# Index load issued from ScalarE's queue; last chunk of the attention with the score banks, a buffer of its own and another order

## Chip, cores and metric

One Trainium2 chip, one of its cores. The metric is the device time of one execution in microseconds (us), lower is better. The engines are TensorE (PE in the profile, PEld for its weight loads), VectorE (DVE), ScalarE (ACT), GpSimd (POOL) and SyncE (SP, which here only issues DMAs; "SPq" and "ACTq" rows are DMAs issued by SP and by ScalarE).

## What is computed

`x` is 4 x 2048 tokens of 512 features. The block is a gated cross attention and a gated, fake-quantised feed-forward block:

```python
x = x + tanh(g_xattn) * xattn(layernorm(x), ctx, mask, wq, bq, wk, bk, wv, bv, wo, bo)
x = x + tanh(g_ffn)   * ffn(layernorm(x), clip_x, clip_down, w_gate, w_up, w_down)

def xattn(q, k, v, ...):         # 16 heads of 32 features, 77 keys
    scores = (q@wq.T + bq) . (k@wk.T + bk) / sqrt(32), masked
    return softmax(scores) . (v@wv.T + bv) @ wo.T + bo

def ffn(x, ...):                 # 512 -> 1408 -> 512, int8 fake quantisation
    scale = sigmoid(clip_x) * max(abs(x)) / 127      # over the whole tensor
    xq = clip(round(x / scale), -128, 127) * scale
    h = quant(silu(xq @ q(w_gate).T) * (xq @ q(w_up).T))   # again one scale for all of it
    return h @ q(w_down).T
```

Both quantisations need a maximum over all tokens, so the kernel has three phases that can't overlap much: attention over all tokens, gate and up projections over all tokens, down projection.

## The kernel before

The attention works on 16 chunks of 512 tokens (`c` from 0 to 15; tile `j` is 128 tokens of a chunk). Each engine's program is written out by hand in its own block, and semaphores order the engines. Fp32 accuracy is had by splitting operands in two fp16 parts, high (written by ScalarE) and low (written by VectorE as the difference), and three products for each (`three`). Of a chunk: ScalarE and GpSimd do the first layernorm (`ln1_sums` to `norm1`, with `scale1` on GpSimd), TensorE transposes and makes queries, `scores(c, half)` makes the scores of half a tile in the `score` banks of PSUM, VectorE subtracts maxima (`s_sub` counts that), ScalarE takes exp, GpSimd normalises (`normalise`) and makes the low part of P (`p_low`), SP transposes both parts by DMA (`transpose_p`, landings in `pt_hi_in` and `pt_lo_in`), `values` multiplies P and V into the four `work` banks, `o_high`/`o_low` split the result, and `project` multiplies by the output weights. `bias(c)` on GpSimd adds the output bias to the residual `xs`, and `residual` on VectorE adds the projection to it (`x2_made`, four to a chunk). `mean2`, `deviations` (ScalarE, into `dv`) and `ln2_maxima` (VectorE) collect what the second layernorm needs. The steady `turn(c)` interleaves scores of chunk c with P times V and projection of chunk c-1.

The last chunk has nothing behind it. `last_turn(15)` ends with chunk 14's projection; then `last_values(half)` multiplies P and V for two tiles at a time, in two halves. Half 0 goes to the `work` banks, half 1 to the `score` banks, and after each half its two tiles are projected, both into `work`. ScalarE's program holds chunk 14's `mean2` and `deviations` and a wait for their maximum (`ln2_max`) before half 0 of the last chunk's `oT_hi`; the last chunk's deviations use the same `dv`. GpSimd's program runs `bias(15)` last. After that come the maximum over all tokens, the scale, and the first quantised chunk; the gate and up projections can't start before.

At the very start VectorE builds a row of indices, `iota`. SP writes it to DRAM (`iota_dram`), loads the key weights `swk`, waits for the write (`iota_out`), and reads the indices back as a column, one to a partition (`part`). From `iota` and `part` VectorE makes the identity matrix `ident`, without which TensorE can't transpose. SP then issues the context, the query weights and more. ScalarE's queue meanwhile issues six small loads (two biases, one element to a descriptor, and four scalars broadcast), counted by `small_in`, and then starts chunk 0's layernorm.

Of the kernel before, what the change touches and what calls it, by code (L numbers as in the profile page):

```python
# [94 lines left out]
def build(nc, x, ctx, mask, g_xattn, g_ffn, wq, bq, wk, bk, wv, bv, wo, bo, clip_x, clip_down,  # L95
          w_gate, w_up, w_down, out):
    stack = ExitStack()
    with stack:  # L98
# [8 lines left out]
        def place(at, *tensors):  # L107
# [51 lines left out]
        (xn, xs, maskb, bo_sb, ls1, ve1, y1, t1, r1, ls2, mx, rs, ri, r2, units, at) = place(  # L159
# [5 lines left out]
            ("r2", [P, 2, H], f32), ("units", [P, H], f32))  # L165
# [94 lines left out]

        def tiles_of(t, n):

            return slice(t, t + n) if isinstance(t, int) else bass.ds(t, n)
# [28 lines left out]
        def _(sp):  # L292
# [38 lines left out]
            sp.wait_ge(iota_out, 16)  # L331
            with nc.allow_non_contiguous_dma(reason="one index to a partition"):
                sp.dma_start(part[:, 0:1], iota_dram).then_inc(part_in, 16)
# [140 lines left out]
        def _(pool):  # L474
# [93 lines left out]
            c = CH - 1  # L568
            normalise(c, 0)
# [7 lines left out]
            bias(c)  # L577
# [19 lines left out]
        def _(pe):  # L597
# [154 lines left out]
            def last_values(half):  # L752

                c = CH - 1
                if half == 0:
                    pe.wait_ge(v_imaged, B * DB)
                    wait(pe, v_loaded, 16 * (c // CB))
                    pe.wait_ge(x2_made, 4 * c)
# [3 lines left out]
                products(range(G), (work, score)[half], slice(half * 2 * P, (half + 1) * 2 * P), slice(0, 2 * P))  # L762
# [22 lines left out]
            def project(c, j):  # L785
                for kb in range(DB):
                    if j == 0 or (c == CH - 1 and j == 2):
                        pe.wait_ge(o_lo, 4 * c + 2 * j + kb + 1)
                    last = three(work[:, j, :], oT_hi[:, j, kb, :], oT_lo[:, j, kb, :],
# [138 lines left out]
        def _(act):  # L928
# [139 lines left out]
            def last_turn(c):  # L1068
# [12 lines left out]
                mean2(c - 1)  # L1081
                deviations(c - 1, 0, 4)

            with nc.allow_non_contiguous_dma(reason="biases of 512 features, one to a partition"):
# [107 lines left out]
            act.wait_ge(ln2_max, c)  # L1192
            for half in range(2):
                tiles = slice(2 * half, 2 * half + 2)
                for g in range(G):
                    act.wait_ge(o_mm, 4 * c + 4 * half + g + 1)
                    nc_a.activation(oT_hi[:, tiles, g, :], by_tile((work, score)[half][:, g, :2 * P]),
                                    ACT.Copy, scale=O_UNIT).then_inc(o_hi, 1)
                for j in (2 * half, 2 * half + 1):
# [4 lines left out]
                    nc_a.activation(dv[:, j, :], x_of(c)[:, j, :], ACT.Square, bias=stat2[:, 0, t],  # L1204
# [50 lines left out]
        def _(dve):  # L1255
# [132 lines left out]
            def residual(c, j):  # L1388
# [6 lines left out]
                v.scalar_tensor_tensor(xt, work[:, j, :], gates[:, 0:1], xt, ALU.mult, ALU.add,  # L1395
# [53 lines left out]
            def last_turn(c):  # L1449
# [20 lines left out]
                ln2_maxima(c - 1)  # L1470
# [98 lines left out]
            def last_maximum(j):  # L1569
                dve.wait_ge(ln2_dev, 4 * c + j + 1)  # L1570
                v.tensor_reduce(stat2[:, 2, 4 * c + j:4 * c + j + 1], dv[:, j, :], AX.X, ALU.max).then_inc(ln2_max, 1)
# [166 lines left out]
```

## Time and profile before

| | |
|---|---|
| median of 3 runs | 1184.06 us (1182.77 to 1185.47) |
| profiled execution | 1185.24 us, of which its span 1183.4 us |
| granted TensorE clock, mean over the span | 0.979 |
| TensorE busy | 1100.7 us (93%) |
| VectorE busy | 911.7 us (77%) |
| ScalarE busy | 722.8 us (61%) |
| GpSimd busy | 535.3 us (45%) |
| DMA | 198.17 MB, mean 167 GB/s |

Busy times are sums over the whole span; a time written as 659.16 is us from the span's start in the profiled execution. That execution was 1.18 us above the median of the three timed runs and lay 1.84 us outside its span.

### The profile page before, as it was taken

The page shows a single profiled execution, that of the slowest core. Times are in us where ns is not written, and L with a number is a line of the kernel's source. Part 1 is how long each engine was busy: PE and PEld are TensorE (multiplying, and loading weights), DVE is VectorE, ACT ScalarE, POOL GpSimd, SP SyncE. Part 2 cuts the span into 40 slices and gives each one's busy share as a digit, 9 for nine tenths or more (in the row PEclk, how much of TensorE's full clock was granted, in tenths as well). Part 3 has the DMA queues.
Part 4 walks back from the last instruction along what each step waited for, and adds up shares of the span by engine and source line. Part 5 has one row for each costly group of instructions (what it writes and reads, how often), then busy time and mean ns, then how long its engine had stood idle before and what let it go on. Part 6 is the DMA issues. An engine that isn't in the chain of part 4 may idle for free. (4 is left out here: it accounts for less than half of the span.)

```text
span 1183.4 us, 17590 instructions
## 1 busy us (share of the span) xinstructions
PE 1100.7 (93%) x6473; PEld 547.1 (46%) x6473; DVE 911.7 (77%) x1348; ACT 722.8 (61%) x1154; POOL 535.3 (45%) x413
## 2 busy tenths in 40 slices
PE   4998999999999999999999769999999999799997
PEld 4554555545554455545554334434444444344443
DVE  4796788778877888877878469989999998656663
ACT  4667778787878878787775334454333333555551
POOL 2066897778877797778876500000000000022231
PEclk9999999999999999999999879999999999899999
DMA  8125655775557655675444536877766220799997
GB/s 272 56 45 140 151 114 144 183 176 115 129 154 185 152 119 150 154 178 125 95 93 111 118 138 207 304 243 245 223 249 223 71 71 18 278 293 312 312 244 107
DMA packets 248624, 198.17 MB, mean 167 GB/s; under 512 B 225624, under 2 KB 226137, under 8 KB 237146
## 3 DMA queue, kind: packets, MB, share of 16 engines
q1 hardware_dynamic: 242298, 180.26, 53.5%
q0 software_dynamic: 4608, 16.78, 7.8%
q8 instruction: 51, 0.84, 0.3%
q10 hardware_dynamic: 1632, 0.01, 0.1%
q14 instruction: 35, 0.29, 0.1%
HBM read 78.63 MB, written 64.25 MB: 121 GB/s over the span
## 5 line engine op out<-in xcount | busy, mean ns | idle before, releaser
L885 PE MATMUL work<-xqT,W_T 128*128 128x512 bf16 x1024 | 235.9, 382 | 5.9 <-DVE hs L1645 5.1
L1218 ACT ACTIVATE sil<-work,wsc 128x512 f32<-128x512 f32 x128 | 87.9, 687 | 123.8 <-PE work L885 122.6
L885 PEld LDWEIGHTS work<-xqT,W_T 128*128 128x128 bf16 x1024 | 97.4, 98 | 137.0 <-DVE hs L1645 14.0
L524 POOL TENSOR_TENSOR Pl<-Pr,Ph 128x1232 f16<-128x1232 f32 x64 | 155.1, 2435 | 5.3 <-ACT Ph L988 5.3
L918 PE MATMUL work<-Wd_T,hq 128*128 128x512 bf16 x704 | 154.2, 382 | 2.9 <-DVE hq L1700 2.9
L585 POOL PARTITION_ALL_REDUCE gmr<-gm x1 | 0.4, 354 | 326.5 <-DVE gm L1678 326.5
L517 POOL TENSOR_TENSOR Pr<-Pr,r 128x1232 f32<-128x1232 f32 x64 | 144.0, 2251 | 5.0
L1358 DVE TENSOR_REDUCE mx<-score 128x8 f32<-128x616 f32 x128 | 101.2, 791 | 30.9 <-PE score L735 30.8
L1645 DVE SCALAR_TENSOR_TENSOR hs<-work,wsc,sil 128x512 f32<-128x512 f32 x128 | 95.5, 747 | 33.3 <-ACT sil L1218 33.3
L510 POOL TENSOR_TENSOR fd<-Pr 128x624 f32<-128x624 f32 x45 | 68.3, 1517 | 98.2 <-ACT Pr L980 98.2
L1650 DVE TENSOR_REDUCE hmax<-hs 128x1 f32<-128x1024 f32 x96 | 108.6, 1131 | 3.3
L918 PEld LDWEIGHTS work<-Wd_T,hq 128*128 128x128 bf16 x704 | 69.3, 99 | 88.9 <-issue 7.3
L1363 DVE TENSOR_TENSOR Pr<-score,mx 128x616 f32<-128x616 f32 x128 | 102.4, 800 | 4.4
L600 PE MATMUL work<-WoT_hi,oT_hi 128*128 128x512 f16 x256 | 98.2, 384 | 5.0 <-DVE oT_lo L1577 5.0
L602 PE MATMUL work<-WoT_hi,oT_lo 128*128 128x512 f16 x256 | 98.0, 383 | 0.0
L601 PE MATMUL work<-WoT_lo,oT_hi 128*128 128x512 f16 x256 | 98.0, 383 | 0.0
L600 PE MATMUL work<-xnT_hi,WqT_hi 128*128 128x512 f16 x256 | 97.0, 379 | 0.6 <-ACT Vb L1096 0.5
L602 PE MATMUL work<-xnT_hi,WqT_lo 128*128 128x512 f16 x256 | 97.0, 379 | 0.0
L601 PE MATMUL work<-xnT_lo,WqT_hi 128*128 128x512 f16 x256 | 97.0, 379 | 0.0
L988 ACT ACTIVATE Ph<-Pr 128x1232 f16<-128x1232 f32 x64 | 78.3, 1224 | 27.0 <-POOL Pr L517 27.0
L885 PE MATMUL score<-xqT,W_T 128*128 128x512 bf16 x384 | 90.7, 379 | 0.0
L980 ACT ACTIVATE Pr<-Pr,qs 128x1232 f32<-128x1232 f32 x64 | 84.0, 1313 | 8.5 <-DVE Pr L1363 8.5
(207 smaller groups left out, 2188.2 us busy)
## 6 DMA issues: line engine op xcount, KB each, us to landing
h_dram<-hs SPq DMA_DIRECT2D x20, 1408.0 KB, 7.8
hl<-h_dram SPq DMA_DIRECT2D x15, 1408.0 KB, 12.2
xs<-in_x SPq DMA_DIRECT2D x16, 1024.0 KB, 4.9
out_x<-xs SPq DMA_DIRECT2D x16, 1024.0 KB, 5.8
x<-out_x SPq DMA_DIRECT2D x16, 1024.0 KB, 10.9
out_x<-y POOLq DMA_DIRECT2D x16, 512.0 KB, 11.7
out_x<-y_more POOLq DMA_DIRECT2D x16, 512.0 KB, 11.6
hl_more<-h_dram SPq DMA_DIRECT2D x5, 1408.0 KB, 11.4
```

What stands on the lines that cost most here:

```text
L517: nc.gpsimd.tensor_tensor(pr, pr, r2[:, j % 2, :].unsqueeze(2).to_broadcast([P, H, KEYS]), ALU.mult).then_inc(p_made, 1)
L524: nc.gpsimd.tensor_tensor(by_head(Pl[:, n, :H * KEYS], KEYS), by_head(Pr[:, j, :]), by_head(Ph[:, n, :H * KEYS], KEYS), ALU.subtract).then ...
L600: nc.tensor.matmul(psum, a_hi, b_hi, start=first, stop=False)
L601: nc.tensor.matmul(psum, a_hi, b_lo, start=False, stop=False)
L602: return nc.tensor.matmul(psum, a_lo, b_hi, start=False, stop=last)
L885: last = nc.tensor.matmul(psum, W_T[:, k, kb, it * P:(it + 1) * P], xqT[:, half, kb, :], start=(kb == 0), stop=(kb == DB - 1))
L918: last = nc.tensor.matmul(work[:, 2 * half + s, :], hq[:, half, it, s * P:(s + 1) * P], Wd_T[:, it, :], start=(it == 0), stop=(it == IB - 1))
L1218: nc_a.activation(sil[:, it % 2, :], gate, ACT.Silu, scale=wsc[:, 0, it:it + 1]).then_inc(sil_made, 1)
L1358: v.tensor_reduce(m8, src, AX.X, ALU.max).then_inc(s_max, 1)
L1363: v.tensor_tensor(dst, src, m8.unsqueeze(3).to_broadcast([P, 2, HG, KEYS]), ALU.subtract).then_inc(s_sub, 1)
L1645: v.scalar_tensor_tensor(hc[:, :, it, :], steps(ups[it % 3]), wsc[:, 1, it:it + 1], steps(sil[:, it % 2, :]), ALU.mult, ALU.mult).then_inc ...
L1650: v.tensor_reduce(hmax[:, c, it // 2:it // 2 + 1], hc[:, :, a:it + 1, :], AX.XYZ, ALU.max, apply_absolute_value=True).then_inc(h_max, 1)
```

## The change

It has two parts. At the start, the read of `part` leaves SP's queue and becomes the first DMA of ScalarE's, behind a wait for `iota_out`; SP no longer waits there. In the last chunk, the two halves of P times V change banks (half 0 in `score`, half 1 in `work`), and so do the projections behind them; the wait of half 0 for chunk 14's residual becomes one for the last maxima subtraction of the scores (`s_sub`), and the old wait moves to half 1; `oT_hi` of half 0 comes ahead of chunk 14's `mean2` and `deviations`, `oT_lo` ahead of its `ln2_maxima`; the last chunk's deviations have their own buffer `dv_last`; and `bias(15)` comes ahead of GpSimd's other work on chunk 15.

```diff
 # buffers: ("dv_last", [P, 4, D], f32) added
+        def projected(c, j):
+            return work[:, j, :] if c < CH - 1 else (score, work)[j // 2][:, j % 2, :]
...
 # SP, start
             sp.dma_start(swk[:], by_block(wk)).then_inc(wk_in, 16)
-            sp.wait_ge(iota_out, 16)
-            with nc.allow_non_contiguous_dma(reason="one index to a partition"):
-                sp.dma_start(part[:, 0:1], iota_dram).then_inc(part_in, 16)
...
 # ScalarE, start
+            act.wait_ge(iota_out, 16)
+            with nc.allow_non_contiguous_dma(reason="one index to a partition"):
+                act.dma_start(part[:, 0:1], iota_dram).then_inc(part_in, 16)
...
 # GpSimd, last chunk
+            bias(c)
             normalise(c, 0)
...
-            bias(c)
...
 # TensorE, last_values and project
                     wait(pe, v_loaded, 16 * (c // CB))
+                    pe.wait_ge(s_sub, 8 * c + 8)
+                else:
                     pe.wait_ge(x2_made, 4 * c)
...
-                products(range(G), (work, score)[half], slice(half * 2 * P, (half + 1) * 2 * P), slice(0, 2 * P))
+                products(range(G), (score, work)[half], slice(half * 2 * P, (half + 1) * 2 * P), slice(0, 2 * P))
...
-                    last = three(work[:, j, :], oT_hi[:, j, kb, :], oT_lo[:, j, kb, :],
+                    last = three(projected(c, j), oT_hi[:, j, kb, :], oT_lo[:, j, kb, :],
...
 # ScalarE, last chunk
-                mean2(c - 1)
-                deviations(c - 1, 0, 4)
...
-            act.wait_ge(ln2_max, c)
...
+                if half == 0:
+                    mean2(c - 1)
+                    deviations(c - 1, 0, 4)
...
-                    nc_a.activation(dv[:, j, :], x_of(c)[:, j, :], ACT.Square, bias=stat2[:, 0, t],
+                    nc_a.activation(dv_last[:, j, :], x_of(c)[:, j, :], ACT.Square, bias=stat2[:, 0, t],
...
 # VectorE, last chunk
-                ln2_maxima(c - 1)
...
-                v.tensor_reduce(stat2[:, 2, 4 * c + j:4 * c + j + 1], dv[:, j, :], AX.X, ALU.max).then_inc(ln2_max, 1)
+                v.tensor_reduce(stat2[:, 2, 4 * c + j:4 * c + j + 1], dv_last[:, j, :], AX.X, ALU.max).then_inc(ln2_max, 1)
...
+                if half == 0:
+                    ln2_maxima(c - 1)
```

The start of ScalarE's program before, in program order: six small loads, the load of a function table, and chunk 0's layernorm sums and squares.

```order
L1085 DMA bk_sb<-in_L_xattn_bk 128x4x1
L1086 DMA bq_sb<-in_L_xattn_bq 128x4x1
L1088 DMA gates<-in_g_xattn 128x1
L1088 DMA gates<-in_g_ffn 128x1
L1088 DMA gates<-in_L_ffn_clip_x 128x1
L1088 DMA gates<-in_L_ffn_clip_down 128x1
L938 ACT_TABLE_LOAD
L938 ACTIVATE xn,ls_99<-xs 128x512 x4
```

The same stretch of ScalarE's program with the change:

```order
L1087 DMA part<-iota_dram 128x1
L1089 DMA bk_sb<-in_L_xattn_bk 128x4x1
L1090 DMA bq_sb<-in_L_xattn_bq 128x4x1
L1092 DMA gates<-in_g_xattn 128x1
L1092 DMA gates<-in_g_ffn 128x1
L1092 DMA gates<-in_L_ffn_clip_x 128x1
L1092 DMA gates<-in_L_ffn_clip_down 128x1
L941 ACT_TABLE_LOAD
L941 ACTIVATE xn,ls_99<-xs 128x512 x4
```

One DMA has come in front; the six loads and all of the layernorm stand behind it and behind its wait.

ScalarE's program around the last chunk before (`Pr` and `Ph` are P of chunk 15, `dv` with four tiles is chunk 14's deviations, L1197 is `oT_hi` of the last chunk, `dv` with one tile its deviations):

```order
L980 ACTIVATE Pr<-Pr,qs 128x16x77 x2
L988 ACTIVATE Ph<-Pr 128x1232 x2
L997 ACTIVATE stat_55<-ls_104 128x4
L1007 ACTIVATE dv,stat_55<-xs,stat_55 128x512 x4
L1197 ACTIVATE oT_hi<-work 128x2x128 x4
L1202 ACTIVATE stat_55<-ls_104 128x1
L1204 ACTIVATE dv,stat_55<-xs,stat_55 128x512
L1202 ACTIVATE stat_55<-ls_104 128x1
L1204 ACTIVATE dv,stat_55<-xs,stat_55 128x512
L1197 ACTIVATE oT_hi<-score 128x2x128 x4
```

And with the change:

```order
L983 ACTIVATE Pr<-Pr,qs 128x16x77 x2
L991 ACTIVATE Ph<-Pr 128x1232 x2
L1200 ACTIVATE oT_hi<-score 128x2x128 x4
L1000 ACTIVATE stat_55<-ls_104 128x4
L1010 ACTIVATE dv,stat_55<-xs,stat_55 128x512 x4
L1208 ACTIVATE stat_55<-ls_104 128x1
L1210 ACTIVATE dv_last,stat_55<-xs,stat_55 128x512
L1208 ACTIVATE stat_55<-ls_104 128x1
L1210 ACTIVATE dv_last,stat_55<-xs,stat_55 128x512
L1200 ACTIVATE oT_hi<-work 128x2x128 x4
```

The first `oT_hi` group has moved up past five instructions and reads `score`; the second reads `work`.

## Rows read from the trace of the kernel before

**Rows 1.** The page's list of engines: busy us, share of the span, instructions.

```profile
PE 1100.7 (93%) x6473; PEld 547.1 (46%) x6473; DVE 911.7 (77%) x1348; ACT 722.8 (61%) x1154; POOL 535.3 (45%) x413
```

**Rows 2.** Timeline, first 15 us: start, us, engine and line, [idle before and releaser].

```profile
0.73 0.46 ACTq L1085 DMA_DIRECT2D bk_sb<-in_L_xattn_bk  x1
...
3.62 0.42 SPq L330 DMA_DIRECT2D swk<-in_L_xattn_wk  x1
...
6.02 0.63 ACT L938 ACTIVATE xn<-xs 128x512 f32<-128x512 f32 x1 [0.68 <-DMA xs<-in_x]
6.37 0.33 SPq L333 DMA_DIRECT2D part<-iota_dram  x1
...
13.89 0.29 DVE L1280 TENSOR_SCALAR ident<-iota,part 128x128 f32<-128x128 f32 x1 [10.04 <-DMA part<-iota_dram]
```

**Rows 3.** DMA issues, first 5 us: count, KB, us from issue to landing.

```profile
xs<-in_x SPq DMA_DIRECT2D x1, 1024.0 KB, 5.3
swk<-in_L_xattn_wk SPq DMA_DIRECT2D x1, 1024.0 KB, 10.0
...
gates<-in_g_xattn ACTq DMA_DIRECT2D x1, 0.5 KB, 4.8
```

**Rows 4.** DMA by queue, 3 to 5 us (q10 is ScalarE's): packets, MB, share.

```profile
q1 hardware_dynamic: 98, 0.79, 95.8%
q10 hardware_dynamic: 84, 0.00, 2.4%
```

**Rows 5.** DMA by queue, 6 to 8 us.

```profile
q10 hardware_dynamic: 257, 0.00, 6.4%
```

**Rows 6.** Timeline, 11 to 30 us: layernorm of chunk 0 and the query weights' unit.

```profile
11.88 0.30 ACT L954 ACTIVATE ve<-ls,fixed 128x4 f32<-128x4 f32 x1
...
15.04 1.05 POOL L486 TENSOR_TENSOR y<-ve,fixed 128x4 f32<-128x4 f32 x1 [12.88 <-issue]
...
17.81 2.93 ACT L960 ACTIVATE xn<-xs,ls,r 128x512 f32<-128x512 f32 x4 [5.64 <-POOL ls L498]
...
20.09 0.15 DVE L1483 TENSOR_REDUCE wm<-bk_sb 128x1 f32<-128x4 f32 x1
...
22.53 0.15 DVE L1489 TENSOR_REDUCE wm<-wm 128x1 f32<-128x2 f32 x1
...
26.55 0.28 PE L683 MATMUL score<-wm,ones_p 128*128 128x1 f32 x2
...
27.95 2.42 ACT L1126 ACTIVATE WqT_hi<-work,wm 128x512 f16<-128x512 f32 x4 [7.21 <-DVE wm L1309]
```

**Rows 7.** Windows: from:to, length; PE, PEld, DVE, ACT, POOL busy; PEclk; DMA.

```profile
659.16:663.25 4.09, 4.09 (x75) 3.27 (x75) 0.00 (x0) 2.78 (x7) 4.09 (x3) 0.58 0.47 58
...
667.98:675.95 7.97, 7.97 (x25) 2.93 (x25) 1.70 (x5) 1.33 (x5) 1.94 (x2) 0.66 0.42 152
675.95:684.04 8.09, 7.82 (x100) 4.38 (x99) 4.13 (x10) 3.13 (x10) 0.00 (x0) 1.00 0.38 130
```

**Rows 8.** Timeline, end of the attention, ScalarE.

```profile
660.36 1.23 ACT L988 ACTIVATE Ph<-Pr 128x1232 f16<-128x1232 f32 x1 [2.96 <-POOL Pr L517]
...
667.08 1.21 ACT L1197 ACTIVATE oT_hi<-work 128x256 f16<-128x256 f32 x4 [2.35 <-DVE stat L1401]
```

**Rows 9.** Timeline, end of the attention, TensorE.

```profile
659.16 0.40 PE L779 MATMUL work<-PT_hi,Vb 128*32 128x256 f16 x8 [2.39 <-DVE xs L1395]
```

**Rows 10.** Timeline, end of the attention, SP's transposes of P (second and fourth tile).

```profile
654.33 1.38 SPq L362 DMA_TRANSPOSE PT_lo<-Pl  x1
...
665.79 1.37 SPq L362 DMA_TRANSPOSE PT_lo<-Pl  x1
```

**Rows 11.** The instructions that write `PT_lo`, 640 to 680 us.

```profile
DMA to landing us min/median/max: 3.4/3.5/3.5
```

**Rows 12.** Timeline, 640 to 670 us, GpSimd.

```profile
642.00 0.22 POOL L514 TENSOR_TENSOR r<-ri,units 128x16 f32<-128x16 f32 x1 [6.72 <-DVE ri L1371]
...
665.04 4.51 POOL L532 TENSOR_TENSOR xs<-xs,bo_sb 128x2048 f32<-128x2048 f32 x1
```

More of the change, by code:

```diff
@@ L158, in build @@
         xn_at = at
-        (xn, xs, maskb, bo_sb, ls1, ve1, y1, t1, r1, ls2, mx, rs, ri, r2, units, at) = place(
+        (xn, xs, maskb, bo_sb, ls1, ve1, y1, t1, r1, ls2, mx, rs, ri, r2, units, dv_last, at) = place(
             at, ("xn", [P, 4, D], f32), ("xs", [P, 4, 4, D], f32), ("maskb", [P, S // P, KEYS], bf16),
@@ L164, in build @@
             ("mx", [P, 2, 8], f32), ("rs", [P, 2, H], f32), ("ri", [P, 2, H], f32),
-            ("r2", [P, 2, H], f32), ("units", [P, H], f32))
+            ("r2", [P, 2, H], f32), ("units", [P, H], f32), ("dv_last", [P, 4, D], f32))
         assert at <= USABLE, at
@@ L1196, in _ @@
                     act.wait_ge(o_mm, 4 * c + 4 * half + g + 1)
-                    nc_a.activation(oT_hi[:, tiles, g, :], by_tile((work, score)[half][:, g, :2 * P]),
+                    nc_a.activation(oT_hi[:, tiles, g, :], by_tile((score, work)[half][:, g, :2 * P]),
                                     ACT.Copy, scale=O_UNIT).then_inc(o_hi, 1)
+                if half == 0:
+                    mean2(c - 1)
+                    deviations(c - 1, 0, 4)
                 for j in (2 * half, 2 * half + 1):
@@ L1394, in residual @@
                 xt = xs[:, c % 4, j, :]
-                v.scalar_tensor_tensor(xt, work[:, j, :], gates[:, 0:1], xt, ALU.mult, ALU.add,
+                v.scalar_tensor_tensor(xt, projected(c, j), gates[:, 0:1], xt, ALU.mult, ALU.add,
                                        accum_out=ls2[:, j:j + 1]).then_inc(x2_made, 1)
@@ L1576, in _ @@
                     dve.wait_ge(o_hi, 4 * c + 4 * half + g + 1)
-                    v.scalar_tensor_tensor(oT_lo[:, tiles, g, :], by_tile((work, score)[half][:, g, :2 * P]), O_UNIT,
+                    v.scalar_tensor_tensor(oT_lo[:, tiles, g, :], by_tile((score, work)[half][:, g, :2 * P]), O_UNIT,
                                            oT_hi[:, tiles, g, :], ALU.mult, ALU.subtract).then_inc(o_lo, 1)
+                if half == 0:
+                    ln2_maxima(c - 1)
                 for j in (2 * half, 2 * half + 1):
```

## Prediction

> **What bounds the kernel now.** I read the page's list of engines first: TensorE is busy 93% of the span [rows 1], so what an edit elsewhere is worth depends on whether TensorE waits there. I then looked at the windows and the timeline for the two places that the change touches, because both are places at which TensorE stands still. At the start it has nothing to do until `ident` exists; VectorE makes it at 13.89, after 10.04 us of waiting for the load of `part` [rows 2]. At the end of the attention TensorE waits 2.39 us for chunk 14's residual before half 0 of the last chunk [rows 9], multiplies P and V from 659.16 to 663.25, and then stands still again until 667.98 [rows 7]. What ends that second wait is ScalarE: its `oT_hi` begins at 667.08, released by VectorE's maximum of chunk 14's deviations [rows 8], 0.90 us ahead of TensorE's first product. Between the two places lies the steady body, which the change doesn't touch. Behind the last chunk come a global maximum and the first quantised tiles; these steps depend on the last residual and move with it.
>
> **The last chunk.** Edits: banks exchanged, `s_sub` in place of the residual wait, `oT_hi` and `oT_lo` first, a buffer of its own, bias first. I walk the new order with old durations.
>
> (1) Half 0 now needs the P parts of two tiles and free score banks. The last low part of tile 1 is issued by SP at 654.33 [rows 10] and lands 3.5 us later [rows 11], at 657.83, instead of a start at 659.16. This saves 1.3 us, but only if something behind it is ready.
> (2) `oT_hi` needs ScalarE, which is now free once `Ph` of tile 3 is done: 660.36 + 1.23 = 661.6 [rows 8]. P times V begun at 657.83 is done by 661.9 even at the pace of before (4.09 us, [rows 7]); its first banks are done earlier. So TensorE's projection begins at 661.6 + 0.90 = 662.5, not 667.98: 5.5 us earlier. Nearly all of this is the removed detour over chunk 14's deviations and their maximum.
> (3) Two projections took 7.97 us, at a mean granted clock of 0.66, that is partly at 1.2 GHz [rows 7]. I keep 7.97, since TensorE again stands still a short time ahead of them: they end at 662.5 + 7.97 = 670.5. At 2.4 GHz throughout they take 7.97 x 0.66 = 5.3 us and would end at 667.8.
> (4) Half 1 waits for the P parts of tile 3. The last is issued at 665.79 [rows 10] and lands at 669.3 by the same 3.5 us. The change doesn't hasten that transpose, so 669.3 is a floor that was hidden before. I take the later, 670.5; before, half 1 began at 675.95. **Gain 5.5 us**, and 6.65 us at most.
> (5) From there to the last product it is 8.09 us as before [rows 7].
>
> The costs of the other edits are nothing, each for a reason. `bias(15)`, 4.51 us, moves into GpSimd's 6.72 us of idle time ahead of 642.00 and out of 665.04 to 669.55 [rows 12]. Left there it would hold residual 0, which by (3) may come from 666.5 on (half of the 7.97 us behind 662.5), for 3 us. In its new place it is done at 642.00 - 6.72 + 4.51 = 639.8; without that cover it would delay the whole softmax chain of the chunk by up to 4.5 us. Chunk 14's four deviations now follow `oT_hi`, ahead of that same residual 0. They and the maximum take what they took between 661.6 and 667.08 [rows 8], 5.5 us, and begin 1.2 us later, so end at about 668.3: residual 0 waits up to 1.8 us, and no product waits for it, because half 1 goes to `work` and that residual reads `score`.
>
> **The start.** The read of `part` leaves SP's queue, which carries `swk` ahead of it. `swk` is issued at 3.62 [rows 2] and lands 10.0 us later [rows 3], at 13.6; the read of `part`, issued at 6.37, comes through behind it, at 13.87. A chunk of x of the same 1024 KB lands in 5.3 us [rows 3]. So `part` alone is worth 0.3 us: the transposes need `swk` too. The question is what delays `swk`. Between 6 and 8 us the DMA engines move 257 small packets of ScalarE's queue at 6.4% of their time, and hardly anything else [rows 5], although `swk` was issued at 3.62. I read this as a backlog in making descriptors, with ScalarE's six small loads (four bytes to a descriptor) ahead of `swk`. With the change these loads are issued behind `iota_out`, after `swk`, so `swk` should land at 3.62 + 5.3 = 8.9 at best, 13.6 at worst. For this backlog the Trainium skill ("Perfetto Trace Analysis", section DMA Instruction — HWDGE) has a mechanism: one descriptor block shared by two sequencers and locked while in use. No row here shows the lock itself.
>
> SP also issues the context and the query weights 2.3 us earlier, since it no longer stands still between 4.04 and 6.37 [rows 2]; they are needed behind `swk`, so this keeps pace with the gain and adds none.
>
> `part` itself is issued at 6.37 as before or a little earlier, and lands after 3.5 us (the shortest landing shown, [rows 11]) to 7.5 us (as now). I take the 4.8 us of a small load of the same form [rows 3]: 11.2, so `ident` comes 2.7 us earlier.
>
> Against this stands ScalarE's own lateness. Its first DMA was issued at 0.73; its first activation could have begun at 6.02 - 0.68 = 5.34 [rows 2], 4.6 us later. Now the queue stands still until 6.37, and has one issue of 0.33 us more: 6.37 + 0.37 + 4.61 = 11.35, which is 5.3 us later than 6.02. The six loads and the layernorm are all behind that wait. The layernorm's chain then ends at 17.81 + 2.93 + 5.3 = 26.1 instead of 20.74 [rows 6]. ScalarE's next work, `WqT_hi`, ran at 27.95, released by VectorE [rows 6]. It can't begin before 26.1 now. So however early `ident` comes, the start gains at most 27.95 - 26.1 = 1.9 us: **gain 1.9 us**, less than the 2.7 of `ident`.
>
> In that chain GpSimd's first power begins 2.86 us behind its input (11.88 + 0.30 against 15.04, [rows 6]). I keep this lag, since nothing in the profile explains it. If it was time that ran beside the wait, it vanishes, ScalarE's bound moves out to 4.7 us, and `ident` binds. With the shortest landing of `part`, 9.9, that is at most 4.0 us.
>
> **Sum.** 5.5 + 1.9 = 7.4 us off the profiled execution's 1185.24 gives 1177.8. That execution is 1.18 us above the median, so the median becomes 1184.06 - 7.4 = **1176.7 us**.
>
> **Rivals.**
> (A) The start gives 0.3 us: `swk` is late for another reason, such as the DMA engines themselves. For it: [rows 5] don't say who is late. Against it: the engines stand nearly idle there. Time 1184.06 - 5.5 - 0.3 = 1178.3. The Trainium skill ("DMA: Bandwidth & Descriptors", section Issuing engines are not separate DMA queues) speaks for this one: another issuing engine saves only the time to issue. By that rule the sum would be 1178.3 too.
> (B) The start gives 4.0 us, as above: 1174.6.
> (C) Full clock in the two projections of half 0, so that half 1 begins at its transposes: 6.65 + 1.9 gives 1175.5.
> (D) The clock stays at 1.2 GHz through half 1, because TensorE now stands still in shorter but more stretches. Half 1's 8.09 us ran at a clock of 1.00 [rows 7]; P times V is 4.09 x 0.58 = 2.4 us of full-clock work and the projections are 5.3, so at half the clock they cost up to 7.7 us more. Net 1184.06 - 7.4 + 7.7 = 1184.4, no change.
> (E) Slower: ScalarE's small loads starve. They carry `small_in`, for which VectorE waits at 20.09 ahead of the maximum of the query weights [rows 6]. Beside packets of 8 KB ScalarE's queue moved 84 packets in 2 us against SP's 98 [rows 4], about one for one. At 42 packets per us, 1664 packets of four bytes (512 for each bias, 128 for each of five others) take 40 us. VectorE's chain from there to 22.53 has 26.55 - 22.53 = 4.0 us before TensorE needs it [rows 6]; so it decides once the small loads land after 20.1 + 4.0 = 24.1. At 6.4 + 40 = 46.4 the start loses 22.3 us: 1184.06 - 5.5 + 22.3 = 1200.9. Against it: the weights' packets are of 2 KB, a quarter, so the same count gives about 10 us, done by 17. By the Trainium skill ("DMA: Bandwidth & Descriptors", section Queues, rings and completion order) a DMA engine alternates between queues packet by packet; [rows 4] agree with it.
>
> **How the numbers follow.** Main 0.40 (1176.7), A 0.22, B 0.14, C 0.13, D 0.05, E 0.03, and 0.03 that the last chunk gains under 3 us for a wait I have not seen. 0.2% of the time, 2.4 us, is about what a measurement of this kernel can tell from no change. Main, A, B and C hold 0.89. The range takes them in: at the low end B less 1.4, since B and C can come together (1.15 us more); at the high end A plus 1.9, of which 1.4 is the spread of single runs before and the rest a somewhat later half 1: 1173.2 to 1180.2. Faster 0.92, the same 0.05 (D and part of the rest), slower 0.03 (E).
>
> **What would show it.** After the change, `swk` should land about 5 us after its issue and `ident` come near 11.2; ScalarE's first activation near 11.3; `WqT_hi` near 26, with no wait for VectorE. In the last chunk `oT_hi` should follow `Ph` directly, TensorE's idle time ahead of the first projection shrink from 4.7 to at most 2.3 us, and half 1 begin within 1.2 us of the landing of `PT_lo`. The prediction is wrong if `swk` still lands 10 us after issue, if VectorE waits long for the biases, if the clock is still at 1.2 GHz in half 1, or if residual 0 turns out to hold TensorE.

## The result and the profile after

The changed kernel takes **1176.27 us** (median of 5 runs, 1175.32 to 1176.38); beside it on the same chip the kernel before took 1184.06 us (5 runs, 1181.25 to 1187.03). The ratio is 0.9926, 95% interval 0.9903 to 0.9949: faster by 7.8 us, or by 6.0 to 11.5. The forecast was 1176.7 us in 1173.2 to 1180.2. The profiled execution took 1176.35 us with a span of 1174.5 us.

The page's engines, span and TensorE first (before: [rows 1]).

```profile
span 1174.5 us, 17546 instructions
...
PE 1089.8 (93%) x6430; PEld 542.0 (46%) x6473; DVE 910.8 (78%) x1348; ACT 722.3 (61%) x1154; POOL 534.8 (46%) x413
```

No other engine became the bound. TensorE's busy time is 10.9 us lower (43 records missing in this trace are a part of that), and the granted clock, mean over the span, is 0.988 and not 0.979: part of the gain is work done at a higher clock, and not only shorter waits. The timeline of the first 26 us (before: [rows 2, 6]):

```profile
3.63 0.42 SPq L334 DMA_DIRECT2D swk<-in_L_xattn_wk  x1
...
11.68 0.29 DVE L1286 TENSOR_SCALAR ident<-iota,part 128x128 f32<-128x128 f32 x1 [7.84 <-DMA part<-iota_dram]
...
17.68 1.06 POOL L487 TENSOR_TENSOR y<-ve,fixed 128x4 f32<-128x4 f32 x1 [15.52 <-ACT ve L957]
...
21.15 0.16 DVE L1488 TENSOR_REDUCE wm<-bk_sb 128x1 f32<-128x4 f32 x1 [3.20 <-DMA gates<-in_L_ffn_clip_down]
...
25.73 2.42 ACT L1130 ACTIVATE WqT_hi<-work,wm 128x512 f16<-128x512 f32 x4 [2.35 <-DVE wm L1315]
```

and the DMA issues of 3 to 8 us, us from issue to landing last (before: [rows 3]):

```profile
swk<-in_L_xattn_wk SPq DMA_DIRECT2D x1, 1024.0 KB, 5.9
...
part<-iota_dram ACTq DMA_DIRECT2D x1, 0.5 KB, 6.3
bk_sb<-in_L_xattn_bk ACTq DMA_DIRECT2D x1, 2.0 KB, 8.9
```

`swk` is issued as before and lands 4.1 us sooner. `ident` is 2.2 us earlier, bound by `part`, and `WqT_hi` is 2.2 us earlier. VectorE now stands 3.20 us for the small loads, which lie behind the new wait. This trace is the luckiest of seven with the same start: over them (this one, after_again, start_only, bias_last, both_order, act_order and values_late below) `ident` comes at 11.68 to 12.91 and `WqT_hi` at 25.73 to 27.99, 26.6 on the mean, which is 1.3 us earlier than in the trace before.

The end of the attention, timeline of all engines (before: [rows 8 to 10]):

```profile
657.21 0.40 PE L782 MATMUL score<-PT_hi,Vb 128*32 128x256 f16 x8 [1.24 <-DMA PT_lo<-Pl]
...
659.56 1.23 ACT L991 ACTIVATE Ph<-Pr 128x1232 f16<-128x1232 f32 x1 [2.95 <-POOL Pr L518]
660.70 1.19 ACT L1200 ACTIVATE oT_hi<-score 128x256 f16<-128x256 f32 x4
...
661.58 0.39 PE L601 MATMUL score<-WoT_hi,oT_hi 128*128 128x512 f16 x1 [1.90 <-DVE oT_lo L1582]
...
665.01 1.48 SPq L363 DMA_TRANSPOSE PT_lo<-Pl  x1
665.06 2.29 DVE L1407 TENSOR_REDUCE stat<-dv 128x4 f32<-128x2048 f32 x1 [2.54 <-ACT dv L1010]
...
668.67 0.40 PE L782 MATMUL work<-PT_hi,Vb 128*32 128x256 f16 x8 [1.74 <-DMA PT_lo<-Pl]
...
679.06 0.20 DVE L1595 TENSOR_SCALAR ve<-stat 128x64 f32<-128x64 f32 x1
```

and three windows of it (columns as in [rows 7]): half 0's P times V, half 0's two projections, half 1.

```profile
657.20:661.50 4.30, 2.47 (x75) 2.17 (x75) 1.36 (x6) 1.94 (x5) 4.22 (x3) 1.00 0.58 78
661.58:667.50 5.92, 5.35 (x24) 2.27 (x24) 3.29 (x6) 3.33 (x11) 2.72 (x2) 1.00 0.82 152
668.67:676.50 7.83, 7.75 (x99) 4.43 (x99) 3.77 (x11) 3.77 (x12) 0.38 (x1) 1.00 0.59 221
```

`oT_hi` follows `Ph` at once, and the granted clock is 1.00 in all three, where before it was 0.58 and 0.66 in the first two [rows 7]. I measure a chunk from its last `Ph`, since from there on the order of the last chunk decides. Half 1 begins 9.11 us behind `Ph` (668.67 - 659.56), before 15.59 (675.95 - 660.36). `ve`, the first step behind the last maximum, comes 19.50 us behind `Ph`; in the trace before it stands at 686.67, 26.31 behind. So **the last chunk gives 6.8 us**. Up to half 1 that is 6.48: the first projection begins 5.60 us sooner behind `Ph` (2.02 for 7.62), the two projections take 5.35 us and not 7.97, and half 1 then waits 1.74 us for its transposes. But `Ph` itself is only 0.80 us earlier (659.56 for 660.36): **of the start, 0.8 us is left at the end of the attention**. At chunk 1 it had been 5.0 us, of which only 2.2 are the start's (below). The other 1.3 us of the span's 8.9 come behind the attention, where 20 us around the first quantised tiles ran at a clock of 0.74 and not 0.66. These are the windows before and after:

```profile
684.00:704.00 20.00, 10.53 (x45) 4.92 (x45) 11.65 (x28) 6.94 (x11) 0.43 (x1) 0.66 0.43 158
```

```profile
676.00:696.00 20.00, 10.13 (x47) 4.92 (x47) 11.33 (x28) 7.02 (x11) 0.42 (x1) 0.74 0.44 158
```

### The profile page after: what moved, and what is told of

Read it like the earlier page. It is cut to its first block and busy times, and to the rows that moved or that the text cites. A ratio compares the mean times of both kernels' runs of the same rounds, so it can differ in the third digit from the quotient of the medians.

```text
span 1174.5 us, 17546 instructions
## 1 busy us (share of the span) xinstructions
PE 1089.8 (93%) x6430; PEld 542.0 (46%) x6473; DVE 910.8 (78%) x1348; ACT 722.3 (61%) x1154; POOL 534.8 (46%) x413
## 5 line engine op out<-in xcount | busy, mean ns | idle before, releaser
L888 PE MATMUL work<-xqT,W_T 128*128 128x512 bf16 x1002 | 232.9, 381 | 7.5 <-DVE hs L1652 5.1
L603 PE MATMUL work<-WoT_hi,oT_lo 128*128 128x512 f16 x248 | 94.0, 379 | 0.0
L601 PE MATMUL work<-WoT_hi,oT_hi 128*128 128x512 f16 x248 | 94.0, 379 | 0.0
L602 PE MATMUL work<-WoT_lo,oT_hi 128*128 128x512 f16 x248 | 94.0, 379 | 0.0
```

Source lines behind the costliest of these rows:

```text
L601: nc.tensor.matmul(psum, a_hi, b_hi, start=first, stop=False)
L602: nc.tensor.matmul(psum, a_hi, b_lo, start=False, stop=False)
L603: return nc.tensor.matmul(psum, a_lo, b_hi, start=False, stop=last)
L888: last = nc.tensor.matmul(psum, W_T[:, k, kb, it * P:(it + 1) * P], xqT[:, half, kb, :], start=(kb == 0), stop=(kb == DB - 1))
```

## The experiments

**The theories.** (T) The last chunk gives nearly all; the start's gain is real at the start and is lost in the body, where TensorE waits for the transposes of P. What brings `swk` forward is that ScalarE's small loads no longer lie ahead of it. Rivals: the start gives its 2 us to the end (S); `swk` was held by the read of `part` in its own queue (Q); in the last chunk the order of one engine alone, or the place of `bias`, is the gain (O).

Ratios are against runs of the kernel before on the same chip (median 1184.28, 1184.44 and 1184.36 us in three sets); each kernel ran 5 to 12 times. "Lead" is how much earlier than in the trace before the last `Ph` of a chunk begins, in each kernel's one profiled execution.

| kernel | lead, chunk 0 | chunk 1 | chunk 13 | chunk 15 | `Ph` to `ve` | median | ratio, 95% |
|---|---|---|---|---|---|---|---|
| before | 0 | 0 | 0 | 0 | 26.31 | 1184.06 | 1 |
| after | 4.88 | 5.00 | 1.78 | 0.80 | 19.50 | 1176.27 | 0.9926 (0.9903-0.9949) |
| after_again | 3.95 | 3.96 | 3.78 | 3.11 | 19.47 | 1176.42 | 0.9933 (0.9908-0.9958) |
| start_only | 2.41 | 0.69 | 0.88 | 0.09 | 26.13 | 1184.49 | 0.9997 (0.9982-1.0012) |
| last_only | 1.04 | 1.12 | 1.02 | 0.96 | 19.46 | 1176.97 | 0.9945 (0.9931-0.9960) |
| bias_last | 4.42 | 1.14 | 0.73 | 0.04 | 20.86 | 1178.45 | 0.9953 (0.9939-0.9966) |
| both_order | 4.42 | 4.45 | 4.21 | 3.23 | 24.86 | 1182.42 | 0.9988 (0.9973-1.0002) |
| act_order | 0.94 | -1.12 | -1.54 | -2.30 | 24.08 | 1181.21 | 0.9973 (0.9959-0.9987) |
| small_late | 6.58 | 4.43 | 4.10 | 3.98 | 26.23 | 1181.40 | 0.9976 (0.9963-0.9990) |
| values_late | 3.60 | 1.19 | -1.81 | -1.55 | 19.51 | 1180.76 | 0.9969 (0.9956-0.9983) |
| part_product | 4.16 | 2.67 | 1.34 | 0.78 | 19.71 | 1174.17 | 0.9910 (0.9883-0.9937) |
| part_product_swk | 3.01 | 2.82 | 3.02 | 2.48 | 19.46 | 1176.13 | 0.9931 (0.9909-0.9953) |
| best | 2.92 | 2.82 | 2.96 | 2.43 | 19.46 | 1176.46 | 0.9936 (0.9912-0.9960) |
| behind | 7.26 | 4.36 | 4.59 | 4.13 | 18.78 | 1175.29 | 0.9924 (0.9908-0.9941) |

### The two parts alone

**start_only**: the kernel before with the read of `part` moved, nothing else.

```diff
-sp.wait_ge(iota_out, 16)
-sp.dma_start(part[:, 0:1], iota_dram).then_inc(part_in, 16)
+act.wait_ge(iota_out, 16)                  # ahead of the six small loads
+act.dma_start(part[:, 0:1], iota_dram).then_inc(part_in, 16)
```

> The kernel before with only the read of `part` moved to ScalarE's queue. Theory: the start and the last chunk give their gains apart, and the start's is cut on its way: in the traces of before and after, chunk 0's `WqT_hi` came 2.2 us earlier and chunk 1's first `Ph` 4.9 us, but chunk 15's only 0.8, since TensorE waited twice for the DMA transposes of P (1.7 us each) while an instruction fetch ran beside them. So about 1 to 3 us faster than before, 1181 to 1183, with `Ph` of chunk 0 near 61.9 as in the change. Rival (the start carries nothing): within 0.5 us of before. Rival (the start carries all that it has at chunk 1): 5 us faster, 1179.

Measured 1184.49 us, 0.9997 (0.9982 to 1.0012): my theory's 1 to 3 us did not come, and the time agrees with the rival that the start carries nothing. S, which wants 0.9984, lies at the interval's edge and isn't excluded by it. In this trace the first `Ph` of chunk 0 came at 64.39 and not near 61.9, and a lead of 2.41 us at chunk 0 is 0.09 at chunk 15; where it went is read below.

**last_only**: the changed kernel with that edit undone.

> The change without its part at the start: `part` is read by SP as before. Theory: the last chunk alone is worth 6.5 to 6.8 us (half 1 begins 6.5 us sooner behind `Ph` of tile 3 than it did), so 1177 to 1178. Rival (the last chunk is worth the 5.5 us of the prediction): 1178.6.

Measured 1176.97 us, 0.9945 (0.9931 to 0.9960), and 19.46 us from `Ph` to `ve`, as in the whole change. By time the last chunk alone gives 6.5 us (4.7 to 8.2), which no measurement here tells from the whole change; that it is nearer to 6.8 than to the 5.5 of the prediction is shown by the traces and not by the time.

### Inside the last chunk

**bias_last**: `bias(c)` behind `p_low(c, 3)` again.

```diff
-            bias(c)
             normalise(c, 0)
 ...
             p_low(c, 3)
+            bias(c)
```

> The change with `bias(15)` put back to the end of GpSimd's program. Theory: bias then ends at 664.3 + 4.5 = 668.8, residual 0 begins there instead of 667.5, residual 1 and the deviations move by 1.3 us, and `oT_hi` of half 1, queued behind them on ScalarE, too: about 1.3 us slower than the change, 1177.6. Rival (bias is free in both places): equal to the change within 0.3 us. Rival (bias holds the softmax chain in its new place): faster than the change.

Residual 0 then waits for GpSimd, and half 1's projection for `oT_lo` behind it; timeline of bias_last:

```profile
665.00 4.51 POOL L533 TENSOR_TENSOR xs<-xs,bo_sb 128x2048 f32<-128x2048 f32 x1
...
669.62 0.75 DVE L1401 SCALAR_TENSOR_TENSOR xs<-score,gates,xs 128x512 f32<-128x512 f32 x1 [1.34 <-POOL xs L533]
...
673.19 0.39 PE L601 MATMUL work<-WoT_hi,oT_hi 128*128 128x512 f16 x1 [1.37 <-DVE oT_lo L1582]
```

`Ph` to `ve` is 20.86: the place of `bias` is worth 1.36 us of the 6.8.

**both_order**: chunk 14's mean, deviations and maxima ahead of `oT_hi` and `oT_lo`, on both engines.

```diff
+mean2(c - 1); deviations(c - 1, 0, 4)      # ScalarE, ahead of half 0's oT_hi
+ln2_maxima(c - 1)                          # VectorE, ahead of half 0's oT_lo
-if half == 0: mean2(c - 1); deviations(c - 1, 0, 4)
-if half == 0: ln2_maxima(c - 1)
```

> The change with chunk 14's `mean2`, `deviations` and `ln2_maxima` put back ahead of `oT_hi` and `oT_lo` of half 0; banks, own buffer and bias stay as changed. Theory: the order is nearly all of the last chunk's gain. Half 0's first product waits for VectorE's maximum again and begins 5.5 us later; half 1 begins at its end instead of at the landing of tile 3: 5 to 6.5 us slower than the change, 1181.5 to 1182.5. Rival (the banks, which let half 0 begin without the residual, carry the gain): at most 2 us slower than the change.

24.86 us from `Ph` to `ve`, 5.36 more than in the changed kernel, and 0.9988 (0.9973 to 1.0002). With the new banks in place the order is worth 5.4 of the 6.8 us; bank, buffer and `bias` without it leave 1.45 us in the trace and nothing certain in time. The other way round, the new order on the old banks, wasn't run, so what the banks are worth under the new order isn't shown.

**act_order**: the same on ScalarE alone.

> The changed kernel with one edit undone: ScalarE makes chunk 14's mean and deviations ahead of half 0's oT_hi, as before; VectorE keeps its new order. Putting both engines' order back took from chunk 15's last Ph to ve 24.86 us instead of 19.50. Theory: the greater part of it is VectorE's maximum (2.29 us) with its wait for the deviations, in front of oT_lo; ScalarE's order alone delays oT_hi by the mean and four deviations, 3.1 us, and the projection by about as much, of which the wait of half 1 for its P parts (first projection 661.6, half 1 668.7, 5.3 us of product between) hides 1.8: Ph to ve is 1.0 to 2.0 us longer, 20.5 to 21.5; time about 1178. Rival: ScalarE's order costs all the 5.4 us, since the deviations wait for chunk 14's residual and clock falls: 24 to 25, time about 1181.

My theory missed here; the rival's number came (24.08). Timeline of act_order:

```profile
666.94 1.17 ACT L1202 ACTIVATE oT_hi<-score 128x256 f16<-128x256 f32 x4
...
667.82 0.61 PE L601 MATMUL score<-WoT_hi,oT_hi 128*128 128x512 f16 x1 [5.08 <-DVE oT_lo L1581]
```

and its windows of TensorE's wait and of the two projections behind it:

```profile
664.00:668.40 4.40, 0.58 (x2) 0.28 (x3) 1.06 (x4) 4.00 (x12) 3.39 (x2) 0.83 0.52 98
668.40:676.00 7.60, 7.60 (x24) 2.70 (x21) 3.39 (x6) 1.02 (x3) 0.38 (x1) 0.65 0.73 213
```

`oT_hi` begins 3.1 us later behind `Ph`, as I had said. I had not counted the clock: TensorE stands still 5.08 us instead of 1.90, the granted clock falls, and the projections take 7.60 + 0.58 us and not 5.35, 2.8 us more. 3.1 + 2.8 less the 1.74 that half 1 no longer waits makes 4.2; 4.6 were measured. ScalarE's order alone holds 4.6 of 5.4 us, and 2.8 of it is clock.

### The start

**small_late**: the kernel before, with ScalarE's six small loads behind `iota_out`; `part` stays on SP's queue behind `swk`.

```diff
+act.wait_ge(iota_out, 16)
 act.dma_start(bk_sb[:], bk.rearrange("(m p) -> p m", p=P)).then_inc(small_in, 16)
```

> The kernel before with one addition: ScalarE waits for iota_out ahead of its six small loads; the read of part stays on SP's queue behind swk. It separates what delays swk. Theory (ScalarE's small loads, issued ahead of swk, delay it): swk lands about 6 us after its issue instead of 10.0, part a little behind it, ident near 10 to 11 (before 13.89), TensorE's first work near 11, though ScalarE's activations come 5 us later than before; WqT_hi about 25.5 to 26.5 as in the changed kernel. Rival (SP's own queue, with the read of part in it, delays swk): swk still lands 10 us after its issue, ident stays at 13.5 or later, WqT_hi at 27.5 or later. In time: start worth at most 2 us of 1184, and the start alone has shown 0 (1184.5 against 1184.3), so 1182 to 1185 by both theories; the trace decides, not the time.

Timeline and DMA issues of small_late:

```profile
5.42 0.33 SPq L333 DMA_DIRECT2D part<-iota_dram  x1
...
9.93 0.29 DVE L1281 TENSOR_SCALAR ident<-iota,part 128x128 f32<-128x128 f32 x1 [6.08 <-DMA part<-iota_dram]
...
17.03 0.16 DVE L1484 TENSOR_REDUCE wm<-bk_sb 128x1 f32<-128x4 f32 x1 [0.82 <-DMA gates<-in_L_ffn_clip_down]
...
23.99 2.42 ACT L1127 ACTIVATE WqT_hi<-work,wm 128x512 f16<-128x512 f32 x4 [2.13 <-DVE wm L1310]
```

```profile
swk<-in_L_xattn_wk SPq DMA_DIRECT2D x1, 1024.0 KB, 5.3
...
part<-iota_dram SPq DMA_DIRECT2D x1, 0.5 KB, 4.5
```

Q falls: with `part` still behind it, `swk` lands in 5.3 us, not 10.0 [rows 3], and `part` in 4.5, not 7.5. It is the small loads ahead of it. The other traces agree: where the small loads are issued behind it (eight traces) `swk` lands in 5.3 to 6.3 us, and where some are issued ahead of it (four) in 8.3 to 10.0. `ident` comes 3.96 us earlier, `WqT_hi` too, nearly twice what the change gives in its own trace, and 0.9976 (0.9963 to 0.9990) is faster by itself, by 1.2 to 4.4 us. The Trainium skill ("DMA: Bandwidth & Descriptors", section Issuing engines are not separate DMA queues) says that another issuing engine saves only the time to issue. These runs agree that moving `part` is no gain of itself (it lands in 6.3 us from ScalarE's queue and in 4.5 from SP's, behind `swk`), but the 4.7 us that one engine's small loads cost another's large one are in no such sum.

**part_product**: no way through DRAM; TensorE multiplies the index row with a one, and VectorE copies the column.

```diff
-(the write of iota_dram, and ScalarE's wait and read of part)
+nc.tensor.matmul(score[:, 3, :1], iota[0:1, :P], ones_p[0:1, 0:1], start=True, stop=True)
+v.tensor_copy(part[:, 0:1], score[:, 3, :1])
```

> The change, but `part` is made by one fp32 product of `iota`'s first partition with a one, so the write to DRAM, the read back and both waits are gone; SP's order of loads is else the same and ScalarE's six loads are issued first thing again. Theory (ScalarE's small loads hold up the weights' descriptors): `ident` comes near 4.5, but TensorE then waits for `swk`, which is issued near 1.2 beside the small loads and lands at 8 to 10; TensorE begins 2 to 4 us sooner than in the change, and the total is 0 to 2 us better. Rival (the DMA engines alone set it): `swk` lands at 1.2 + 2 x 2.7 = 6.6, right behind the first chunk of x.

Timeline and DMA issues of part_product:

```profile
4.18 0.29 DVE L1285 TENSOR_SCALAR ident<-iota,part 128x128 f32<-128x128 f32 x1
...
9.92 2.37 PE L616 MATMUL work<-ident,swk 128*128 128x128 f32 x10 [5.97 <-DMA swk<-in_L_xattn_wk]
```

```profile
swk<-in_L_xattn_wk SPq DMA_DIRECT2D x1, 1024.0 KB, 8.6
```

`ident` is there at 4.18, and `swk`, now behind the small loads again, takes 8.6 us: the same cause from the other side. The first product with `swk` comes 2.1 us before the changed kernel's (12.03). 1174.17 us is the lowest median here, but its interval covers that of the change.

**part_product_swk**: that, with `swk` issued ahead of `x`.

> As part_product, with `swk` issued ahead of the first chunk of x. Theory: `swk` lands near 6 (the 5.3 us that the first load takes), TensorE begins near 6 instead of 12.03, x lands near 9 and ScalarE's layernorm of chunk 0 starts there, 2.4 us sooner than in the change; TensorE's transposes of x are then bound by that chain. `WqT_hi` near 21 instead of 25.7, total 1 to 3 us better than the change. Rival: the queries' weights or the context, which SP issues behind both, bind instead, and nothing is gained over part_product.

Measured 1176.13 us. TensorE transposes `swk` at 6.94, but then waits for the context and ScalarE for `x`, and `WqT_hi` runs at 25.97 (part_product 23.73), not near 21: the rival came. What is loaded first only changes who waits.

### Where the start's gain goes

**after_again**: the changed kernel unaltered.

> The changed kernel once more, unaltered, beside the others: a second profile and a second ratio. Theory: the gain that the start has at chunk 0 (4.9 us in the first profile, 4.4 in two others with the same start) is taken back by waits of TensorE for the DMA transposes of P, which fall anew in each execution: the ratio is again near 0.993, and the profile shows about 4.4 to 5 us at chunk 0 but 0 to 3.5 at chunk 15. Rival (the loss belongs to the program and not to the execution): the same chunks lose the same time as in the first profile.

Same time, 1176.42 us (single executions 1173.81 to 1179.26), but another trace: a lead of 3.11 us at chunk 15 where the first had 0.80. The first lost 3.25 us in chunk 2, the second 0.1. Even last_only, whose start is that of before, leads by 1.04 us at chunk 0.

My theory put these losses down to the waits for the transposes alone. The traces show another cause beside them: **the granted clock behind a wait, in steps that come in some executions and not in others**. TensorE waits 2.31 or 2.32 us ahead of the values' weights in all fourteen traces. Windows of the 3 us behind that wait, in before and in after:

```profile
45.56:48.56 3.00, 3.00 (x14) 3.00 (x15) 1.56 (x3) 0.00 (x0) 0.00 (x0) 0.50 0.00 0
```

```profile
43.32:46.32 3.00, 3.00 (x26) 2.69 (x27) 2.33 (x4) 0.00 (x0) 0.00 (x0) 1.00 0.00 0
```

From there to the first `Ph` of chunk 0 it takes 18.6 us in seven traces (clock 1.00 over the first 18 us) and 20.2 in the other seven (0.91). Of the seven kernels with the changed kernel's start, two are slow here (start_only, act_order) and five are not, so it isn't the start that decides. Between the first and the last `Ph` of chunk 0 the traces of before and part_product alone lose another 1.1 us. So the lead of 4.88 us at chunk 0 is 2.2 from the start and 2.6 of clock that the trace before lost and this one didn't.

At chunk 1 it happens again. First the wait for the transposes and then the 6 us behind it, timeline and window of before:

```profile
104.02 0.62 PE L779 MATMUL work<-PT_hi,Vb 128*32 128x512 f16 x8 [2.37 <-DMA PT_lo<-Pl]
```

```profile
104.02:110.02 6.00, 6.00 (x84) 3.31 (x88) 2.61 (x4) 4.44 (x10) 1.52 (x1) 1.00 0.59 220
```

and the same of start_only:

```profile
101.71 0.61 PE L776 MATMUL work<-PT_hi,Vb 128*32 128x512 f16 x8 [2.38 <-DMA PT_lo<-Pl]
```

```profile
101.71:107.71 6.00, 6.00 (x56) 3.08 (x60) 1.01 (x2) 4.39 (x9) 1.50 (x1) 0.72 0.61 218
```

The waits are equal, the clocks are not, and 6 us at 0.72 cost the 1.7 us of lead that start_only loses in chunk 1. In seven traces the clock is 0.72 to 0.77 there, and each of them loses 1.5 to 3.3 us in chunk 1; in the other seven it is 1.00, and none loses over 0.2. What decides between the two isn't shown: the waits are 2.2 to 4.0 us in the first group and 1.7 to 2.4 in the second.

So one execution's lead is a property of the kernel only to some microseconds; what repeats counts. What repeats is the step ahead of chunk 14. TensorE's wait there, from the timelines of before, after and small_late in this order:

```profile
597.37 0.61 PE L779 MATMUL work<-PT_hi,Vb 128*32 128x512 f16 x8 [0.69 <-DMA PT_lo<-Pl]
```

```profile
138.44 1.04 PE L782 MATMUL work<-PT_hi,Vb 128*32 128x512 f16 x8 [1.67 <-DMA PT_lo<-Pl]
...
596.56 0.62 PE L782 MATMUL work<-PT_hi,Vb 128*32 128x512 f16 x8 [1.65 <-DMA PT_lo<-Pl]
```

```profile
593.32 0.61 PE L779 MATMUL work<-PT_hi,Vb 128*32 128x512 f16 x8 [0.73 <-DMA PT_lo<-Pl]
```

It is 0.69 to 0.73 us in before, last_only and small_late, and 1.17 to 1.65 in all the others but values_late, whose order differs. Between chunk 13 and chunk 15 each of those with the longer wait loses 0.5 to 1 us of lead (the changed kernel 1.78 to 0.80), the three with the short one 0 to 0.1. At 138.44 the first product of eight took 1.04 us, and the clock of 136 to 144 us was 0.80 and 0.77, so this wait costs more than its length.

**values_late**: half 0 of P times V one step of scores later, for more slack.

```diff
                 scores(c, 2)
-                values(c - 1, 0)
                 scores(c, 3)
+                values(c - 1, 0)
```

> The changed kernel, but in the steady body half 0 of P times V of the chunk before comes behind the scores of quarter 3 (some 3.6 us later) instead of behind those of quarter 2. The changed kernel lost up to 4 us of its early gain by chunk 14 where TensorE stood ahead of P times V and waited for the transposes of P (1.67 and 1.65 us). Theory: these waits are what eats the start's gain; with 3.6 us more slack they vanish, chunk 14's lead over before is 3 us or more, time about 1174. Rival: the body is not bound by the landing of these transposes; what is done later in P times V delays the projections, the residual and the bank exchange behind it, and the body becomes longer by 1 us or more per chunk: time 1185 or more.

The rival, in a milder form. TensorE's waits from 60 to 650 us (us in total, times, longest), of after and then of values_late:

```profile
PE score L601 <- DVE Pr L1369: 6.4, 17, 0.8
PE work L782 <- DMA PT_lo<-Pl: 6.1, 6, 2.1
```

```profile
PE score L601 <- DVE Pr L1369: 10.6, 31, 0.8
...
PE work L782 <- DMA PT_lo<-Pl: 2.4, 1, 2.4
```

The waits for the transposes fall by 3.7 us, five of six gone, and 4.2 us of waits for the scores' subtraction come in their place. There is no wait for them ahead of chunk 14, and no lead is lost there (-1.81 at chunk 13, -1.55 at chunk 15), as it would be if that loss is these waits' doing. But the lead falls by 0.25 us a chunk from chunk 1 to 13, and the time is 1180.76. This place has no slack to give.

### Toward a better last chunk

**best**: part_product_swk, and SP transposes the high parts of tiles 2 and 3 ahead of both low ones.

```diff
-Ph(2), Pl(2), Ph(3), Pl(3)     # SP's transposes in the last chunk
+Ph(2), Ph(3), Pl(2), Pl(3)
```

> As part_product_swk, and in the last chunk SP transposes both high parts of tiles 2 and 3 before both low parts. Theory: half 1's landing, for which TensorE waited 1.74 us in the change, comes 0.6 us earlier because the last low part no longer queues behind the high part of its tile: half 1 begins 0.6 us sooner; total 0.6 us better than part_product_swk. Rival: the transposes share the DMA engines, so the last one lands when it did.

Half 1 begins 8.33 us behind `Ph` (after: 9.11), and `ve` comes 19.46 behind it, as ever. Timeline of best:

```profile
666.26 0.40 PE L789 MATMUL work<-PT_hi,Vb 128*32 128x256 f16 x8 [0.96 <-DMA PT_lo<-Pl]
...
668.52 1.18 ACT L1204 ACTIVATE oT_hi<-work 128x256 f16<-128x256 f32 x4
...
669.40 0.39 PE L605 MATMUL work<-WoT_hi,oT_hi 128*128 128x512 f16 x1 [0.67 <-DVE oT_lo L1588]
```

ScalarE had two of the last chunk's own deviations ahead of half 1's `oT_hi`: the 0.8 us turned into a wait for them.

**behind**: part_product with SP's new order, and those deviations and their maxima behind half 1's `oT_hi` and `oT_lo`.

> The changed kernel with three edits: part comes from one product of the index row with a one instead of by DRAM; SP transposes both high parts of tiles 2 and 3 of the last chunk ahead of the low ones; and the last chunk's own deviations and maxima of tiles 0 and 1 follow half 1's oT_hi and oT_lo. With the first two, half 1 began 0.8 us sooner behind Ph (8.33 against 9.11) but the end of the attention stayed 19.46 us behind it. Theory: those deviations, which ended 0.0 us ahead of half 1's oT_hi at 668.52, hid the gain; moved behind, oT_hi comes at 667.5 or before, Ph to ve is 18.5 to 18.9 us, time 1173 to 1176. Rival: the maxima now pile up behind the last residual (2 x 0.68 us) and take back what oT_hi gives: Ph to ve 19.4 to 20.2, time 1174 to 1177.

`oT_hi` comes piece by piece right behind the products, and `ve` 18.78 us behind `Ph`, 0.7 sooner. Timeline of behind:

```profile
665.51 0.71 ACT L1204 ACTIVATE oT_hi<-work 128x256 f16<-128x256 f32 x2 [3.82 <-PE work L789]
...
675.01 0.20 DVE L1602 TENSOR_SCALAR ve<-stat 128x64 f32<-128x64 f32 x1
```

1175.29 us, 0.9924 (0.9908 to 0.9941): no more than the change itself can be told from this. That start and last chunk of small_late and behind together would be faster than either is likely from their parts, but it was not tried.

## Why the prediction was right, step by step

The total was right, 1176.7 for 1176.27, and its closeness is luck: two terms missed with opposite sign. The last chunk was put at 5.5 us and gives 6.8; the start was put at 1.9 and gives 0.8 in this trace and nothing that start_only's time can show.

Steps 1 and 2 of the last chunk held: P times V began at its transposes, and the first projection 2.02 us behind `Ph` (predicted 2.14), which is 5.60 us of gain for the 5.5 said. **Step 3 failed**: "I keep 7.97". The clock was 1.00 and the two projections took 5.9 us; rival C, put at 0.13, was what happened. The reason I gave for keeping the old pace, that TensorE again stands still ahead of them, was right in kind and wrong in size: it stood 1.90 us, and act_order shows the lower clock at 5.08. Step 4 then went by its floor: the transposes of tile 3, issued 665.01 and landing 3.7 us later. Predicted floor 8.94 us behind `Ph`, measured 9.11. Step 5 held within 0.3 us. The cost of nothing for `bias` had its cover, and bias_last showed the price without it, 1.36 us. Residual 0 did wait for the moved deviations, 3.1 us and not up to 1.8, since the faster projection was done by 664.4 (it began at 667.47, behind the maximum of 665.06). "No product waits for it" was true of half 1's P times V only. The path that I left out runs from residual 0 over the last chunk's own deviations to half 1's `oT_hi` on ScalarE, and it had no slack: in bias_last residual 0 comes 1.39 us later behind `Ph`, and `ve` 1.36.

At the start the backlog was right (small_late), and ScalarE's first activation at 11.36 too (11.35 said). `ident` at 11.68 stood near the 11.2 said, by two misses: the read of `part` was issued 1.0 us sooner than I took (5.36 for 6.37) and landed 1.5 us more slowly (6.3 for 4.8). **Two terms were wrong.** The bound "ScalarE's layernorm ends at 26.1" did not bind: the lag of GpSimd, which I kept, vanished (`y` at 17.68, 0.15 us behind `ve`), so the layernorm ended at 23.38 and `ident` bound. I had named that, and 2.2 us at `WqT_hi` lie near the 1.9 by luck. And the sum took a gain at the start for a gain at the end. "Between the two places lies the steady body, which the change doesn't touch" is the step that failed: ahead of chunk 14 a longer wait for P's transposes takes back 0.5 to 1 us in every kernel with a changed start but small_late and values_late. The larger steps at chunks 0 to 2 are a fall of the clock behind a wait, 1.1 to 1.7 us each, in the three largest with another 1.0 to 1.7 us of waiting for the transposes; since kernels of the same start fall on both sides of them, nothing shows that they belong to the change. An estimate from these: 1.3 us at `WqT_hi`, the mean of seven traces, less 0.5 to 1 leaves 0.3 to 0.8 us; after against last_only gives 0.7 by their medians, and start_only -0.2 (-1.4 to 2.1). That the start carries nothing at all is as little shown as the 1.9. Rival A gave the nearest number for the start, 0.3, for a reason that small_late refutes. Rival D (clock low through half 1) did not come, nor E: the last small load landed at 21.1, ahead of the 24.1 of the prediction. But with TensorE 2.2 us ahead that bound had moved too: VectorE's chain behind the small loads ended at 23.75 and TensorE loaded its result at 24.07, so 0.3 us more would have begun to cost.

What stays open: why P's transposes land later in some executions and, ahead of chunk 14, in every kernel with a moved start but small_late (and values_late); only that they do is shown. Ahead of chunk 14 SP issues a 1 MB store of x directly behind the transpose (593.22 behind 591.66 in after); whether the two disturb each other wasn't tried, and the same order at 632.21 goes with a landing of 3.5 us. Nor is it known why the clock behind a wait falls in one execution and not in the next. Open too is the 1.3 us behind the attention. From `ve` to the end of the span the fourteen traces take 495.0 to 497.6 us, with no pattern by kernel, so I count it as chance.

## What to carry to other kernels

At a drain, put what the next product needs ahead of statistics that nobody waits for yet; a TensorE wait of 1.9 us cost its length, one of 5.1 us cost 2.8 us more in clock on the work behind it. Don't book a gain at the start at the end: measure the lead at several points on the way, and twice, because one trace's body is not another's. Where a lead jumps, read the granted clock of the few microseconds behind TensorE's last wait before looking for a cause in the kernel. If a large load is late, look at the small loads that other engines issued ahead of it, not only at its own queue.

## What the hardware showed unexpectedly

- Six small loads of ScalarE (1536 packets, four bytes each), issued from 0.73 us on, made SP's 1 MB load of 3.62 land after 10.0 us and not 5.3 (before against small_late), while ScalarE's queue took 6.4% of the DMA engines' time [rows 5]. Issued behind it, `bk_sb` itself takes 8.9 us in the changed kernel to land.
- GpSimd's first power began 2.86 us behind its input when that was ready at 12.2 us [rows 6] and 0.15 us behind it at 17.5 us. In the four traces whose input was ready by 12.2 it began at 14.08 to 15.04; in the ten whose input came at 16.0 or later it followed within 0.2 us. It looks like a fixed time from somewhere ahead of it, run beside the wait; its cause wasn't tried.
- The length of a TensorE wait doesn't say what it costs. Behind 2.37 us the next 6 us ran at a granted clock of 1.00 in before, behind 2.38 at 0.72 in start_only; a wait of 1.65 us left 1.00 (after, 596 to 600 us), and one of 1.67 us came with 0.80 (136 to 140 us, where TensorE was busy 2.33 us of 4). Such a fall costs 1.1 to 1.7 us each time in these traces, more than the start's part of this change.
